# A two-layer graph attention kernel: four adjacency steps to a mask word instead of two

### What does this kernel compute?

```python
def _L0_gnn_ref(h, adj, a):             # layer 0: slope 0.01, values h
    src, dst = h @ a1, h @ a2
    e = src[:, None] + dst[None, :]
    e = jnp.where(e > 0, e, 0.01 * e)
    e = jnp.where(adj > 0, e, NEG_INF)
    return jax.nn.softmax(e, axis=1) @ h
...
def _L1_gnn_ref(h, adj, W, a):          # layer 1: slope 0.2, values Wh = h @ W, elu at the end
...
x = _layernorm(x + _L0_gnn_ref(x, adj, L0_gnn_a))
x = _layernorm(x + _L1_gnn_ref(x, adj, L1_gnn_W, L1_gnn_a))
```

### Which lines change?

A mask word now holds four steps in four bits. Every step of supertiles 1 to 7 gets a pack of its own (the first of four is a plain AND, the others an AND and an OR into the same word); the word is turned and copied after its fourth pack, so a supertile of layer 0 has 8 packs, 2 sets of transposes and 2 copies in place of 4, 4 and 4. `mask_t` is half as large, and the looks go from 16 to 8. All adjacency is loaded in one 8-bit format, from supertile 1 on with 4 loads a supertile in place of 8. Weights carry one of four factors, set by small additional instructions of ScalarE and four memsets of GpSimd. Five packs of supertile 1 stand in steps 4 to 7 of supertile 0, where there was one.

```diff
-BIT = (0x20202020, 0x04040404)
-WEAKER = 2.0 ** 7
+KW = 4
+NV_WORDS = KB // KW
+BIT = (0x20202020, 0x10101010, 0x08080808, 0x04040404)
+KEPT = (0xE0E0E0E0, 0xD0D0D0D0, 0xC8C8C8C8, 0xC4C4C4C4)
+WEAKER = (1.0, 2.0 ** 4, 2.0 ** 6, 2.0 ** 7)
-LATE_LOOKS = (2, 4, 6)
+LATE_LOOKS = (2, 6)
-        mask_t = sb("mask_t", [P, NQ, NU, TI * P], U32)
+        mask_t = sb("mask_t", [P, NQ, NV_WORDS, TI * P], U32)
...
+        def steps_ahead(layer, q, k):
+
+            if layer == 1:
+                return ()
+            if is_first(q):
+                return {4: ((1, 0),), 5: ((1, 1),), 6: ((1, 2), (1, 3)), 7: ((1, 4),)}.get(k, ())
+            if k + 5 < KB:
+                return ((q, k + 5),)
+            return () if is_last(q) else ((q + 1, k + 5 - KB),)
+
+        def word_ahead(layer, q, k):
+
+            if layer == 1:
                 return None
+            if k == 2 and not is_first(q):
+                return q, 1
+            return (q + 1, 0) if k == 6 and not is_last(q) else None
...
+            for j in range(KW):
+                nc.gpsimd.memset(weaker[:, j::KW, :], WEAKER[j]).then_inc(weaker_set, 1)
...
+                if later(q):
+                    nc.gpsimd.dma_start(enc8[:, u], adj_v[q, u]).then_inc(adj_landed[u][KP - 1], 16)
...
-                loads = {0: (0,), 3: (1,), 5: (2,), 6: (3,)} if layer == 0 and not (is_first(q) or is_last(q)) else {}
+                loads = {0: (1,), 3: (2,), 5: (3,), 6: (0,)} if layer == 0 and not (is_first(q) or is_last(q)) else {}
...
+            def pack(q, k):
+
+                v, j = mask_at(k)
+                piece = encw[:, k // KP, :, k % KP * P:(k % KP + 1) * P]
+                dve.wait_ge(adj_landed[k // KP][KP - 1], 16 * (q + 1))
+                if j == 0:
+
+                    if not is_second(q):
+                        dve.wait_ge(turned, words_kept(q, v) - NV_WORDS)
+                    apart(dve, q)
+                    nc.vector.tensor_scalar(packs[:, v, :, :], piece, KEPT[0], None, ALU.bitwise_and).then_inc(packed, 1)
+                else:
+                    dve.wait_ge(packed, steps_packed(q, k) - 1)
+                    nc.vector.scalar_tensor_tensor(packs[:, v, :, :], piece, KEPT[j], packs[:, v, :, :],
+                                                   ALU.bitwise_and, ALU.bitwise_or).then_inc(packed, 1)
...
-                    if pair_ahead(layer, q, k):
-                        pack(*pair_ahead(layer, q, k))
-                    elif k and pair_ahead(layer, q, k - 1):
-                        extract(*pair_ahead(layer, q, k - 1))
+                    for step in steps_ahead(layer, q, k):
+                        pack(*step)
+                    if word_ahead(layer, q, k - 1):
+                        extract(*word_ahead(layer, q, k - 1))
...
-                        elif pair_ahead(layer, q, k):
-                            turn_pair(*pair_ahead(layer, q, k))
+                        elif word_ahead(layer, q, k):
+                            turn_word(*word_ahead(layer, q, k))
```

More of the change, by code:

```diff
@@ L29 @@
 NOT_BINARY = 0xC3C3C3C3
-NARROW = 0xC4C4C4C4
-BIT = (0x20202020, 0x04040404)
-WEAKER = 2.0 ** 7
+KW = 4
[3 more added lines that the diff above has]
+WEAKER = (1.0, 2.0 ** 4, 2.0 ** 6, 2.0 ** 7)
 EPI = (13, 16)
@@ L95, in fast_attention @@
         xout = sb("xout", [P, TI, F], F32)
+        xt_all = sb("xt_all", [P, TI * (XP - 1), P], F32)
+        weaker = sb("weaker", [P, KB, 1], F32)
         ident = sb("ident", [P, P], F32)
@@ L131, in fast_attention @@
         s_prod, d_prod = spare(NQ - 1)[:, 0:2 * TI], spare(NQ - 1)[:, 2 * TI:4 * TI]
-        xt_all = mask_t[:, NQ - 2, :, :].rearrange("p u i -> p (u i)").bitcast(F32).rearrange("p (n i) -> p n i", i=P)
         spare_rows = resid[:, :, :].rearrange("p t d -> p (t d)")
@@ L177, in fast_attention @@
         packed = sem("packed")
+        weaker_set = sem("weaker_set")
         turned = sem("turned")
@@ L248, in fast_attention @@
         lone_mean = enc[:, 0, 0, :].rearrange("p (t d) -> p t d", d=F)
-        enc8 = [enc[:, :, :, :].bitcast(dt) for dt in (FP8, E5M2)]
+        enc8 = enc[:, :, :, :].bitcast(E5M2)
         encw = enc[:, :, :, :].bitcast(U32)
-        mask_looks = mask_t[:, :, :, :].rearrange("p q (v h) i -> p (q v) h i", h=2)
+        mask_looks = mask_t
         enc16 = enc[:, :, :, :].bitcast(BF16)
@@ L311, in all_supertiles, with steps_packed, words_kept @@
                 body(layer, NQ - 1)
[L313 to L327, removed]
-                return None
-            return next_pair(q, k // KP)
+        def steps_packed(q, k):
+            return KB * (q - 1) + k + 1
+        def words_kept(q, v):
+            return KB + NV_WORDS * (q - 1) + v + 1
+        def steps_ahead(layer, q, k):
[8 more added lines that the diff above has]
+            if layer == 1:
+                return None
+            if k == 2 and not is_first(q):
+                return q, 1
+            return (q + 1, 0) if k == 6 and not is_last(q) else None
         def mask_at(block):
-            return block // KP, block % KP
-        def is_weak(g):
-            return mask_at(g)[1] == 1
+            return block // KW, block % KW
         def lot_of(g):
@@ L344, in b_lots @@
             if layer == 0:
-                return 3 * lot_of(g) + (3 if is_weak(g) else 2)
-            return 3 * len(LOTS) + 2 * (g + 1)
+                return 3 * lot_of(g) + 2 + (0 if mask_at(g)[1] == 0 else 3 if lot_of(g) else 1)
+            return 3 + 5 + 2 * (g + 1)
         def s_lots(layer, q):
@@ L535, in load_adj @@
                 elif later(q):
[L536 to L539, removed]
+                    pool.wait_ge(packed, steps_packed(q - 1, KP * u + KP - 1))
+                if later(q):
+                    nc.gpsimd.dma_start(enc8[:, u], adj_v[q, u]).then_inc(adj_landed[u][KP - 1], 16)
+                else:
+                    for h in halves:
+                        cs = slice(h * P * NB, (h + 1) * P * NB)
+                        nc.gpsimd.dma_start(enc8[:, u, :, cs], adj_v[q, u][:, :, cs]).then_inc(adj_landed[u][h], 16)
             load_adj(0, 0, (0,))
@@ L563, in _ @@
                     load_adj(1, i // KP)
+            load_adj(2, 0)
             def body(layer, q):
@@ L568, in body @@
                           5: epilogue_end}
-                loads = {0: (0,), 3: (1,), 5: (2,), 6: (3,)} if layer == 0 and not (is_first(q) or is_last(q)) else {}
+                loads = {0: (1,), 3: (2,), 5: (3,), 6: (0,)} if layer == 0 and not (is_first(q) or is_last(q)) else {}
+                if is_last(q + 1):
+                    loads.pop(6, None)
                 groups = {}
@@ L582, in body @@
                         for u in loads.get(k, ()):
-                            load_adj(q + 1, u)
+                            load_adj(q + 1 if u else q + 2, u)
                     for g in groups.get(k, ()):
@@ L621, in _ @@
             pool.wait_ge(lone_set, 1)
-            pool.wait_ge(packed, pairs(NQ - 1, NU - 1))
+            pool.wait_ge(packed, steps_packed(NQ - 1, KB - 1))
             nc.gpsimd.tensor_tensor(lone_mean, wide(lone[:, :], F), meanv[:, :].unsqueeze(1).broadcast_to([P, TI, F]),
@@ L652, in exps_of_lot, with exps_of_group @@
                 nc.scalar.activation(bcol[:, 1, c0:c1], dcen[:, c0:c1], ACT.Exp, scale=SLOPE[0]).then_inc(b_set, 1)
[L653 to L662, removed]
+                act.wait_ge(b_set, 3 * n + 2)
+                groups = bcol[:, :, c0:c1].rearrange("p s (g b) -> p s g b", b=NB)
+                for first, step, j in (((0 + 1, KW, 1),) if n == 0 else ((0, KW, 2), (1, KW, 3), (3, KW, 1))):
+                    weak = groups[:, :, first::step, :]
+                    nc.scalar.activation(weak, weak, ACT.Copy, scale=WEAKER[j]).then_inc(b_set, 1)
+            def exps_of_group(g):
                 d, b = by_group(dcen), bcol[:, :, :].rearrange("p s (g b) -> p s g b", b=NB)[:, :, g]
@@ L667, in exps_of_group @@
                 nc.scalar.activation(b[:, 0], d[:, g], ACT.Exp)
-                nc.scalar.activation(b[:, 1], d[:, g], ACT.Exp, scale=SLOPE[1]).then_inc(b_set, 2 - odd)
-                if odd:
-                    even_out(b, b_lots(1, g) - 1, g)
+                nc.scalar.activation(b[:, 1], d[:, g], ACT.Exp, scale=SLOPE[1]).then_inc(b_set, 1)
+                act.wait_ge(weaker_set, KW)
+                act.wait_ge(b_set, b_lots(1, g) - 1)
+                apart(act, g)
+                nc.scalar.activation(b, b, ACT.Copy, scale=weaker[:, g, :]).then_inc(b_set, 1)
             def exps_of_s(layer, q0, q1):
@@ L742, in body @@
                         compare(layer, q, k, range(0, 1))
-                        exps_of_group(NQ - 1, 1)
+                        exps_of_group(NQ - 1)
                         compare(layer, q, k, range(1, NB))
@@ L762, in body @@
                         if k == 6:
-                            exps_of_group(q - 2, is_odd(q))
+                            exps_of_group(q - 2)
                     if layer == 0 and is_last(q):
```

(36 more changed lines are left out.)

### What did one profiled run look like?

The page is one execution under the profiler, slowest core; times in us unless marked ns, Lnnn a source line. Parts: engine busy times, 40 slices in busy tenths (PEclk is TensorE's granted clock), DMA queues, the critical chain, the costliest instruction groups (busy, mean ns, idle before and its releaser), DMA issues.

```text
span 412.9 us, 11989 instructions
## 1 busy us (share of the span) xinstructions
PE 388.3 (94%) x4530; PEld 378.8 (92%) x4530; DVE 361.0 (87%) x691; ACT 330.7 (80%) x609; POOL 268.7 (65%) x316
## 2 busy tenths in 40 slices
PE   4889999999999999999999999999999999999980
PEld 2788999999999999999998999999999999999970
DVE  3899889987888998988989999799899999899883
ACT  4878994958779697887978799969989797979810
POOL 5744296693968959597681218577767677685731
PEclk9899999999999999999999999999999999999995
DMA  7999949999999999999800000000000000000000
GB/s 135 103 105 105 105 31 102 104 71 98 72 100 103 75 100 79 98 89 95 71 15 2 14 15 2 10 18 2 28 2 27 2 25 0 25 0 27 2 26 17
DMA packets 39166, 21.68 MB, mean 53 GB/s; under 512 B 2128, under 2 KB 39120, under 8 KB 39120
## 3 DMA queue, kind: packets, MB, share of 16 engines
q0 software_dynamic: 33792, 16.78, 51.7%
q1 hardware_dynamic: 4240, 3.25, 2.8%
q10 hardware_dynamic: 1088, 1.05, 0.8%
HBM read 69.31 MB, written 2.10 MB: 173 GB/s over the span
## 4 chain that ended last, share of the span: by engine, by line
PE 52%; DVE 20%; issue 12%; POOL 10%; DMA 2%; ACT 1%; DVEq 0%; POOLq 0%; ACTq 0%
PE acc L1406 49%; DVE neg L957 5%; DVE split L940 3%; DVE pos L969 3%; DMA enc<-in_adj 2%; PE tb L1302 2%; DVE packs L814 1%; ACT neg L728 1%; POOL scr L400 1%; POOL scr L398 1%; POOL scr L419 1%; POOL scr L416 1%; POOL scr L403 1%; DVE scr L985 1%; POOL scr L427 1%
## 5 line engine op out<-in xcount | busy, mean ns | idle before, releaser
L1406 PE MATMUL acc<-wmov,pos 128*128 128x195 bf16 x2000 | 344.2, 248 | 4.8 <-DVE pos L969 3.6
L1406 PE MATMUL acc<-wmov,neg 128*128 128x195 bf16 x2000 | 344.1, 248 | 0.0
L728 ACT ACTIVATE neg<-srcb,dcol 128x512 int8<-128x512 f32 x512 | 300.3, 779 | 0.0
L1406 PEld LDWEIGHTS acc<-wmov,pos 128*128 128x128 fp8e5 x2000 | 196.1, 98 | 9.2 <-DVE pos L969 6.3
L1406 PEld LDWEIGHTS acc<-wmov,neg 128*128 128x128 fp8e5 x2000 | 196.0, 98 | 2.4 <-issue 1.0
L969 DVE SCALAR_TENSOR_TENSOR pos<-mask_t,neg 128x512 uint32<-128x512 uint32 x128 | 102.1, 798 | 13.1
L957 DVE SCALAR_TENSOR_TENSOR neg<-mask_t,neg 128x512 uint32<-128x512 uint32 x128 | 105.3, 822 | 3.9 <-ACT neg L728 2.0
L539 POOL DMA_DIRECT2D enc<-in_adj x64 | 49.0, 769 | 8.8 <-PE tb L1302 4.1
L398 POOL TENSOR_TENSOR scr<-scr,acol 128x260 f32<-128x260 f32 x14 | 13.3, 948 | 57.7 <-issue 43.3
L985 DVE TENSOR_REDUCE scr<-acc 128x130 f32<-128x390 f32 x60 | 32.2, 559 | 5.6 <-PE acc L1406 4.0
L381 POOL TENSOR_TENSOR split<-val,bcol 128x520 f32<-128x520 f32 x15 | 16.5, 1103 | 22.7 <-DVE scr L443 12.1
(11 more groups left out here) (156 smaller groups left out, 344.1 us busy)
## 6 DMA issues: line engine op xcount, KB each, us to landing
enc<-in_adj POOLq DMA_DIRECT2D x64, 256.0 KB, 11.3
x_chunks<-in_x ACTq DMA_DIRECT2D x4, 256.0 KB, 5.4
x_rows<-xout SPq DMA_DIRECT2D x8, 128.0 KB, 5.9
resid<-x_rows SPq DMA_DIRECT2D x8, 128.0 KB, 2.1
out<-xout SPq DMA_DIRECT2D x8, 128.0 KB, 1.7
resid<-in_a SPq DMA_DIRECT2D x1, 64.0 KB, 4.5
ablk<-in_a SPq DMA_DIRECT2D x4, 0.2 KB, 5.5
resid<-in_w SPq DMA_DIRECT2D x2, 16.0 KB, 6.4
```

The source lines that it names most:

```text
L728: ins = nc.scalar.activation(signed[:, k % SR, b // 2, :, b % 2], srcb[:, q % 2, :], ACT.Sign, bias=dcol[:, layer, c:c + 1])
L1406: ins = nc.tensor.matmul(acc[t][:, side * WP:side * WP + WC], m[:, b // 2, t * P:(t + 1) * P, b % 2], wmov[:, layer, c, side * WP:side * W ...
```

### How fast was the old version?

| what | value |
|---|---|
| median of 3 runs | 415.81 us (415.4 to 415.95) |
| the profiled execution, its span | 414.51 us, 412.9 us |
| PE busy | 388.3 us (94%) |
| DVE busy | 361.0 us (87%) |
| ACT busy, POOL busy | 330.7 us (80%), 268.7 us (65%) |
| idle of PE before the products, of it by DVE `pos` | 4.8 us, 3.6 us |
| packs (L814), copies out of `tb` (L822) | 28 of 710 ns, 28 of 683 ns |
| looks (L803) | 16 of 1213 ns |
| loads of adjacency (L539) | 64 of 256 KB, 11.3 us to landing |

### What was expected?

TensorE was taken to set the pace of layer 0 from supertile 1 on, and to be fully busy in layer 1. Sum: -6.3 + 0.8 + 2.0 + 0.3 = -3.2 us, so 412.6 us, range 409.6 to 416.4 us.

### Did it help?

The edit cost 1.4% of the run time.

The changed kernel took 421.23 us (median of 4 runs, 420.78 to 422.24), the kernel before beside it 415.61 us. The ratio is 1.0143, with a 95% interval from 1.0115 to 1.0170: 5.6 us slower.

What follows compares the result with a forecast made beforehand.

Steps and rivals of the forecast that it cites:

- Price of the transposes: Layer 0, TensorE: each set of eight transposes removed saves about 0.45 us; 14 of 28 sets, 6.3 us in all.
- VectorE full: Layer 0 from supertile 1 on: VectorE's added packs just fit beside TensorE's need; 0.8 us charged for remaining stalls.
- VectorE's 23.2 us a supertile: Layer 0: VectorE's 21.7 us of work a supertile plus 1.5 us for packs gained less copies lost.
- TensorE's 23.3: Layer 0: TensorE's need a supertile after the change, 24.2 us less 0.9 us for the transposes removed.
- The room of VectorE: Layer 0 before the change: VectorE busy 23.35 us of 26, taken as 21.7 us of a supertile.
- All eight packs of a supertile: Layer 0, VectorE: four more packs a supertile at 0.72 us each, less two copies of 0.69 us, 1.5 us more.
- Half as many loads: Layer 0: fewer loads should shorten VectorE's masks, 829 ns on average, giving back half a microsecond to one a supertile.
- Four more packs in supertile 0: Supertile 0, VectorE and TensorE both busy: four more packs take 2.9 us, of which 2.0 us count on the path.
- The four memsets ahead of the first load: Start of the kernel: four memsets before the first load cost about 0.3 us.
- The eight looks fewer in layer 1: Layer 1: eight looks fewer free 9.7 us of VectorE, but TensorE doesn't wait there, so worth nothing.
- The way to the other side: Layer 0: VectorE limits every supertile, masks no shorter, loads late; 6.3 us shrink to 2, about 417 us; slower 0.20.

### Why was the prediction wrong?

The forecast was 412.6 us (409.6 to 416.4), a gain; 421.23 us were measured, 5.6 us slower than the kernel before beside it. The main cause is that the added packs made VectorE the engine that sets the pace of layer 0. With half of the packs left out, so that a supertile has four of them as before the change, and all else as changed, the kernel took 408.3 us; with them 421.23. A supertile of layer 0 takes 23.40 us without that half and 25.35 with it, against 24.65 before the change.

**Price of the transposes, 0.45 us a set, 14 of 28 sets gone.** Right as a price, where TensorE sets the pace: with half of the packs, two sets put back into each supertile cost 0.88 us of it. But the sum took the whole 6.3 us as earned, and with all packs putting the 14 sets back changed the time from 421.23 to 421.76 us only. They had gone from steps in which TensorE now waits for `pos`: those waits rose from 0.8 to 4.8 us between 64 and 194 us.

**VectorE full, but with 0.8 us of stalls in all.** This is the step that failed. It set VectorE's 23.2 us a supertile against TensorE's 23.3 and called the difference almost free. TensorE's need came out right, 23.40 us where it has no gap, partly by luck: it was worked out from 24.2 us a supertile, a count of masks in a stretch, where the first masks of supertiles 4 to 7 lie 24.65 us apart. But with all packs these supertiles run 25.35 - 23.40 = 1.95 us over TensorE's need, 5.9 us in supertiles 4 to 6 alone, where 0.8 us was charged for all. The three parts of that step:

- The room of VectorE was read from its busy share of 90%. Over supertiles 4 to 6 it was busy 21.98 us of each before, and not 21.7, and 23.80 after, 0.6 more than the 23.2 of the sum. Of the 2.67 us that it was idle in each, 1.55 were still idle after, when it set the pace: 0.8 of them stand before `pos`, which must wait for its `neg` (their starts lie 0.79 us apart at a length of 0.69), and 0.5 before `neg`, for the signs of ScalarE. 23.80 and 1.55 are the 25.35 us of a supertile.
- All eight packs of a supertile were sized at 0.72 us. The two that read one operand took 0.63, but the six that read two took 0.82, up to 1.10 beside GpSimd's epilogue of the supertile before, where the kernel before had a copy out of `tb` at 0.68.
- Half as many loads were to shorten the masks. They didn't (829 to 826 ns), because the loads were not what lengthened them: a mask that began at 163.33 us, as a load was issued at 163.27, took 0.66 us, while masks beside GpSimd's additions and multiplications over 256 or 260 columns took 0.92 to 1.22.

The Trainium skill, page "SBUF — State Buffer", section "Who interferes with whom", has the rule: "A DVE instruction with two SBUF inputs contends with a GpSimd instruction that reads SBUF, not with one that only writes it". The trace agrees: the packs of two operands and the masks have two such inputs and took up to 1.22 us beside that arithmetic, and the copies out of `tb`, whose source is PSUM, took 0.68.

**Four more packs in supertile 0, 2.0 us.** Right for the packs, but a late load was left out of the sum. In all, supertile 1 began 2.4 us later than before the change. The first pack stands at the landing of a load of 512 KB issued 16 to 18 us ahead, in one execution with a wait of 2.08 us. With that pack one step later the wait was gone and supertile 1 began 1.4 us later than before the change; the four packs took 1.9 us there, by the time from the mask ahead of them to supertile 1.

**The four memsets ahead of the first load, 0.3 us.** Too much: the first load was issued at 3.17 us instead of 3.04, and the three after it at 5.48 instead of 5.53.

**The eight looks fewer in layer 1, worth nothing.** Right: VectorE had 9.7 us less to do and TensorE was busy without a gap either way, 25.00 us of 25 from 345 to 370 us.

**Behind the last store** nothing was forecast. The profiled execution before ended 5.5 us after it, the changed kernel's and those of its five variants 6.5 to 7.1 us. What makes this microsecond was not tried and is left open.

**The way to the other side** that was named, VectorE as the limit in every supertile, masks no shorter and loads that land late for packs, is what happened, though a late load was seen in supertile 0 alone. At 417 us its price was too low: it left 2 us of the 6.3 us as a gain, where a supertile came out 0.70 us longer than before.

### What carries over to other kernels?

When work is moved from one engine to another, the receiver's room is not its idle share (here more than half of the idle time, 1.55 of 2.67 us a supertile, stayed when the engine was the limit): count the starts of its instructions over one period, with the gaps of dependent pairs, and compare that with what the relieved engine will need. Two engines whose needs lie within a few per cent of each other, as 23.2 and 23.3 us did in the sum here, can change places, and then the saving lies in the waits of the relieved one. A cross of two experiments, the cost taken out and the saving put back, showed this in four numbers.

### What did the runs show of the hardware?

A pack with one source in SBUF took 0.42 us (at 173.44 us of the changed kernel), and one with two took 0.68. Beside GpSimd's arithmetic the first took 0.83 (at 160.87), about twice its time, the second up to 1.10 (at 155.14). The Trainium skill, page "VectorE: DVE Perf Modes", section "Mode 2×_2P — use both read ports for one tensor", says that this form reads one tensor through both ports and needs SBUF; the 0.42 us fit that, and so do the 0.68 us of the copies from PSUM.

TensorE's mean granted clock from 10 to 38 us, a part of which can run at 1.2 GHz and the rest at 2.4 (in the changed kernel the clock was 0.50 from 16 to 20 us and 1.00 from 22 us on), came out at 0.94, 0.88, 0.82 and 1.00 in executions of the kernels whose instructions there differ little. The changed kernel's profile, at 0.88, had its last 16 small projections spread over 3.52 us where the kernel before, at 0.94, took 1.90.
